# Gated attention with its projections in float32r parts, and the last layer's weights loaded later

**Trace summary.** One profiled execution on the slowest core, in us unless ns is written; L12 is line 12 of the kernel. 1 busy time (PEld: TensorE's weight loads), 2 busy tenths in 40 slices (PEclk: granted clock), 3 DMA queues, 4 the chain that ended last, 5 costly groups with the idle time before them and its releaser, 6 DMA issues. The chain is left out here.

```text
span 3079.5 us, 89598 instructions
## 1 busy us (share of the span) xinstructions
PE 2914.8 (95%) x34642; PEld 2276.4 (74%) x34642; DVE 2223.1 (72%) x5778; ACT 1577.7 (51%) x2906; POOL 1182.6 (38%) x1274
## 2 busy tenths in 40 slices
PE   7999799999998999869997999999998999999978
PEld 6888545555556888747776888888886888888864
DVE  7777666666654666668887777788776788878766
ACT  6777321112114777537774333333335777777756
POOL 6777200000004777554540000000004677777753
PEclk9999899999998999979998999999998999999989
DMA  5000266666551000011111333332330000000001
GB/s 159 19 10 8 70 194 185 180 181 178 168 169 35 12 10 10 2 53 26 26 25 57 112 104 104 104 98 97 104 112 16 12 10 10 8 10 10 10 1 55
DMA packets 110871, 212.03 MB, mean 69 GB/s; under 512 B 18737, under 2 KB 30449, under 8 KB 110194
## 3 DMA queue, kind: packets, MB, share of 16 engines
q1 hardware_dynamic: 110194, 209.03, 23.0%
q10 hardware_dynamic: 512, 0.92, 0.1%
HBM read 198.34 MB, written 5.77 MB: 66 GB/s over the span
## 5 line engine op out<-in xcount | busy, mean ns | idle before, releaser
L384 PE MATMUL ps<-parts 128*128 128x512 f32 (+3 forms) x1568 | 624.2, 398 | 33.0 <-DVE parts L1002 18.6
L385 PE MATMUL ps<-parts 128*128 128x512 f32 (+3 forms) x1568 | 565.6, 361 | 0.0
L386 PE MATMUL ps<-parts 128*128 128x512 f32 (+3 forms) x1568 | 563.8, 360 | 0.0
L318 POOL TENSOR_TENSOR rstd<-mv,eps 128x4 f32<-128x4 f32 x106 | 21.2, 200 | 999.1 <-DVE mv L301 999.1
L1945 ACT ACTIVATE work<-ps 128x512 f32<-128x512 f32 x272 | 162.4, 597 | 443.2 <-PE ps L386 442.9
L384 PEld LDWEIGHTS ps<-parts 128*128 128x128 f32 (+2 forms) x1568 | 299.4, 191 | 105.3 <-ACT work L837 26.3
L582 POOL TENSOR_TENSOR work<-work 128x512 f32<-128x512 f32 x256 | 266.9, 1043 | 275.0 <-DVE work L972 275.0
L386 PEld LDWEIGHTS ps<-parts 128*128 128x128 f32 (+2 forms) x1568 | 299.2, 191 | 46.4
L385 PEld LDWEIGHTS ps<-parts 128*128 128x128 f32 (+2 forms) x1568 | 301.4, 192 | 20.7
L1910 PEld LDWEIGHTS ps<-early,work 128*128 128x128 f32 x2176 | 281.8, 192 | 18.9 <-DVE pause L1999 0.3
L1910 PE MATMUL ps<-early,work 128*128 128x128 f32 x2176 | 288.4, 276 | 0.1
(11 more groups left out here) (296 smaller groups left out, 6074.7 us busy)
## 6 DMA issues: line engine op xcount, KB each, us to landing
work<-gate_rows SPq DMA_DIRECT2D x128, 512.0 KB, 5.6
work<-expert_rows SPq DMA_DIRECT2D x512, 128.0 KB, 3.0
work<-gate_rows SPq DMA_DIRECT2D x128, 256.0 KB, 7.0
work<-in_ctxT SPq DMA_DIRECT2D x72, 192.0 KB, 2.4
out<-x SPq DMA_DIRECT2D x16, 256.0 KB, 2.3
work<-work SPq DMA_DIRECT2D x224, 16.0 KB
work<-work SPq DMA_DIRECT2D x16, 128.0 KB, 2.3
early<-in_l0f_w SPq DMA_DIRECT2D x1, 1536.0 KB
```

The costliest lines, as they stand in the source:

```text
L384: T.matmul(out, lh, rh, start=True, stop=False)
L385: T.matmul(out, lh, rl, start=False, stop=False)
L386: return T.matmul(out, ll, rh, start=False, stop=True)
```

**Old kernel.**

- median time of 3 runs: 3079.76 us (3079.65 to 3083.96)
- the profiled execution: its span: 3079.5 us
- busy share of the span: TensorE, weight load, VectorE, ScalarE, GpSimd: 95%, 74%, 72%, 51%, 38%
- stretch 450 to 600 us, inside the gated attention: TensorE busy: 147.41 of 150 us, granted clock 1.00
- same stretch: VectorE, ScalarE, GpSimd busy: 96.62, 27.45, 11.70 us
- same stretch: DMA engines: 61% busy, 177 GB/s

**Reference program.**

```python
rw = gating(h, sim_matrix, gates)                 # weights of 16 experts for each row, h = layernorm(x)
q = einsum('bte,bted->btd', rw, einsum('btc,ecd->bted', h, q_proj))   # 128 -> 64, k and v likewise
scores = where(causal, einsum('bqd,bkd->bqk', q, k) / sqrt(64), -inf)
attn = einsum('bqk,bkd->bqd', softmax(scores), v)
mixed = attn[:, :, None, :] * rw[..., None]
y = einsum('bted,edc->btc', mixed, o_proj)        # x = x + tanh(g_ffn[0]) * y
```

**Patch.** Each weighted tile is now split into two float32r tiles: ScalarE copies it (`high`), GpSimd subtracts this copy from the tile (`low`). The expert weights are split in the same way once, at the start of the block. A projection of a pair takes ten float32r matmuls in place of four in float32: for each expert three for queries and keys (high x high, low x high, high x low), and two for values, whose high and low weights stand side by side in one 128-column tile. There are two buffers of each part, and two of the weighted tile in place of four. The order of the work on ScalarE, GpSimd and VectorE is rewritten around the splits: `probs` and `take_probs` now stand behind a `high` of the same slot, and `mix` behind the `weight` of its slot. The broadcast weights take the room of the last layer's attention weights, which are loaded during the third layer's attention and no longer at the start; their gain is applied where they are split.

```diff
+    late = c.late = res("late", [P, 4 * 8 * D])
+    for i, (n, parts) in enumerate((("l3_wq", P), ("l3_wk", DC), ("l3_wv", DC + 1), ("l3_wo", P))):
+        c.w[n] = late[0:parts, i * 8 * D:(i + 1) * 8 * D]
...
+        self.others += [(w[n][:, :], d[n]) for n in ("nvcol", "gncol", "nkcol")]
...
-        ve.wait_ge(self.null, 16 * len(self.nulls))
-        V.tensor_scalar(c.w["l3_wq"], c.w["l3_wq"], c.w["gncol"][:, 0:1], None, ALU.mult)
...
+            for n in ("l3_wk", "l3_wq", "l3_wv", "l3_wo"):
+                sp.dma_start(c.w[n], d[n]).then_inc(c.l3_in, 16)
...
-    NP, NW, NHW, NM = NE0 // 2, 4, 4, 4
-    w = c.carve()
+    NP, NW, NHW, NPART, NM = NE0 // 2, 4, 2, 4, 4
+    w, late = c.carve(), c.carve(c.late)
+    spent, raw = c.carve(c.early[:, 0:2 * NHW * GT]), c.carve(c.early[:, 16 * GT // 2:16 * GT // 2 + 6 * GT])
+    r = c.carve(c.parts)
-    hw = [w([2, GT]) for _ in range(NHW)]
-    wide, split = [w([2, GT]) for _ in range(NW)], [w([2, GT]) for _ in range(NM)]
-    qk, kT, v2, vd = w([GT]), w([GT]), w([GT]), w([TG, P])
-    sm, ex, pn, pT = w([TG, P]), w([TG, P]), w([TG, P]), w([TG, P])
+    hw = [spent([2, GT]) for _ in range(NHW)]
+    hwh, hwl = [r([2, GT]) for _ in range(NPART)], [r([2, GT]) for _ in range(NPART)]
+    wqk_high, wqk_low, wv_both = r([NE0, P]), r([NE0, P]), r([NE0, P])
+    wide, split = [late([2, GT]) for _ in range(NW)], [w([2, GT]) for _ in range(NM)]
+    ex, pn, pT = raw([TG, P]), raw([TG, P]), raw([TG, P])
+    qk, kT, v2, vd = raw([GT]), raw([GT]), raw([GT]), w([TG, P])
+    sm = w([TG, P])
...
+            def low(g, p):
+
+                pool.wait_ge(high_ready, g * NP + p + 1)
+                G.tensor_tensor(hwl[p % NPART], hw[p % NHW], hwh[p % NPART].bitcast(FP), ALU.subtract).then_inc(low_ready, 1)
+
+            def weights_low(i):
+                e = HALVES[i]
+                pool.wait_ge(w_high, 2 * i + 1)
+                G.tensor_tensor(wqk_low[:, e, :], weights[:, e, 0:P], wqk_high[:, e, :].bitcast(FP), ALU.subtract).then_inc(w_low, 1)
+                pool.wait_ge(w_high, 2 * i + 2)
+                G.tensor_tensor(wv_both[:, e, DH:P], weights[:, e, P:QKV], wv_both[:, e, 0:DH].bitcast(FP), ALU.subtract).then_inc(w_low, 1)
+            row_norms(0), weights_low(0)
+            norm.rstd(pool, 1), weights_low(1)
+            row_norms(1)
+            for p in range(6):
+                low(0, p)
             norm.rstd(pool, 2)
-            with pool.Fori(0, n - 3) as g:
-                row_norms(g + 2), norm.rstd(pool, g + 3)
-            row_norms(n - 1)
...
+            low(0, 6), low(0, 7), low(1, 0), low(1, 1)
+
+            def body(it):
+                for u in range(2):
+                    g = it * 2 + u
+                    for s in range(NP):
+                        if s == 0 and left(g + 2):
+                            row_norms(g + 2)
+                        if s < NP - 2 and left(g + 1):
+                            low(g + 1, s + 2)
+                        if s >= NP - 2 and left(g + 2):
+                            low(g + 2, s - NP + 2)
+                        if s == 5 and left(g + 3):
+                            norm.rstd(pool, g + 3)
+
+            by_twos_and_two(pool, n // 2, body)
...
-                te.wait_ge(hw_ready, g * NP + p + 1)
+                te.wait_ge(low_ready, g * NP + p + 1)
                 if p == 0:
                     need(te, v2_out, g - 1)
                 for e in range(2):
-                    at = (2 * p + e) * QKV
-                    T.matmul(ps_q[u], c.w["l0f_w"][:, at:at + P], hw[p % NHW][:, e, :], start=(p == 0 and e == 0), stop=(p == NP - 1 and e == 1))
-                for e in range(2):
-                    at = (2 * p + e) * QKV + P
-                    last = T.matmul(ps_v[u][e * DH:(e + 1) * DH, :], c.w["l0f_w"][:, at:at + DH], hw[p % NHW][:, e, :],
-                                    start=(p == 0), stop=(p == NP - 1))
+                    x, head, tail = 2 * p + e, p == 0 and e == 0, p == NP - 1 and e == 1
+                    high, rest = hwh[p % NPART][:, e, :], hwl[p % NPART][:, e, :]
+                    T.matmul(ps_q[u], wqk_high[:, x, :], high, start=head, stop=False)
+                    T.matmul(ps_q[u], wqk_low[:, x, :], high, start=False, stop=False)
+                    T.matmul(ps_q[u], wqk_high[:, x, :], rest, start=False, stop=tail)
+                    T.matmul(ps_v[u], wv_both[:, x, :], high, start=head, stop=False)
+                    last = T.matmul(ps_v[u], wv_both[:, x, :], rest, start=False, stop=tail)
                 last.then_inc(pair_done, 1)
...
+                if p in (0, NP // 2):
+                    te.wait_ge(w_low, 2 + p // 2)
                 if p == 1:
                     te.wait_ge(spec_out, 1)
                 project(0, 0, p)
-                if p == 3:
+                if p == 4:
...
+            def high(g, p):
+
+                act.wait_ge(hw_ready, g * NP + p + 1)
+                if not (isinstance(g, int) and g == 0 and p < NPART):
+                    act.wait_ge(pair_done, g * NP + p - NPART + 1 if p >= NPART else g * NP - (NPART - 1 - p))
+                A.activation(hwh[p % NPART], hw[p % NHW], ACT.Copy).then_inc(high_ready, 1)
+
+            def weights_high(i):
+                e = HALVES[i]
+                A.activation(wqk_high[:, e, :], weights[:, e, 0:P], ACT.Copy).then_inc(w_high, 1)
+                A.activation(wv_both[:, e, 0:DH], weights[:, e, P:QKV], ACT.Copy).then_inc(w_high, 1)
...
             take_hT(0, 0), squares(0)
+            weights_high(0), weights_high(1)
...
-            gate_exp(1), take_gates(1, 1)
+            for p in range(4):
+                high(0, p)
+            gate_exp(1)
+            high(0, 4), high(0, 5)
+            take_gates(1, 1)
+            high(0, 6), high(0, 7), high(1, 0), high(1, 1)
 
             def body(it):
                 for u in range(2):
                     g = it * 2 + u
-                    take_products(g, u)
-                    if left(g + 2):
-                        take_hT(g + 2, u)
-                        squares(g + 2)
-                    take_values(g)
-                    probs(g)
-                    if left(g + 2):
-                        gate_exp(g + 2)
-                    take_probs(g)
-                    if left(g + 2):
-                        take_gates(g + 2, u)
+                    for s in range(NP):
+                        if s == 0:
+                            take_products(g, u)
+                            if left(g + 2):
+                                take_hT(g + 2, u)
+                                squares(g + 2)
+                        if s == 3 and left(g + 2):
+                            gate_exp(g + 2)
+                        if s < NP - 2 and left(g + 1):
+                            high(g + 1, s + 2)
+                        if s >= NP - 2 and left(g + 2):
+                            high(g + 2, s - NP + 2)
+                        if s == 0:
+                            take_values(g)
+                        if s == 2:
+                            probs(g)
+                        if s == 3:
+                            take_probs(g)
+                        if s == 4 and left(g + 2):
+                            take_gates(g + 2, u)
...
-                    ve.wait_ge(pair_done, g * NP + p - NHW + 1 if p >= NHW else g * NP - (NHW - 1 - p))
+                    ve.wait_ge(low_ready, g * NP + p - NHW + 1 if p >= NHW else g * NP - (NHW - 1 - p))
                 V.tensor_tensor(hw[p % NHW], bc(hT[u], 1, 2), wide[p % NW], ALU.mult).then_inc(hw_ready, 1)
...
-            for p in range(NHW):
+            weight(0, 0, 0), weight(0, 0, 1)
+            for p, parts in ((2, (0, 1, 2, 3)), (3, (4, 5, 6)), (4, (7, 8)), (5, (9, 10))):
+                for part in parts:
+                    routing(1, 1, part)
                 weight(0, 0, p)
-            for part in range(11):
-                routing(1, 1, part)
             ve.wait_ge(n2_ready, 2 * TG)
-            norm.vector(ve, 2)
-            for p in range(NHW, NP):
-                weight(0, 0, p)
+            norm.take_moments(ve, 2)
+            weight(0, 0, 6)
+            norm.scale(ve, 2)
+            weight(0, 0, 7)
             weight(1, 1, 0), weight(1, 1, 1)
...
                     for s in range(NP):
-                        if s >= 5:
-                            mix(g, s - 5)
                         if s == 0 and left(g - 1):
                             mix(g - 1, 3)
                         if s < NP - 2 and left(g + 1):
                             weight(g + 1, 1 - u, s + 2)
                         if s >= NP - 2 and left(g + 2):
                             weight(g + 2, u, s - NP + 2)
+                        if s >= 5:
+                            mix(g, s - 5)
```

More of the change, by code:

```diff
@@ L109, in setup @@
     place("l2f_g", [W2N]), place("l2f_u", [W2N]), place("l2f_d", [W2N // P, D])
[L110 to L113, removed]
+    late = c.late = res("late", [P, 4 * 8 * D])
```

(54 more changed lines are left out.)

**After the run.** Change in run time: +2.6%.

| | before | after |
|---|---|---|
| median time | 3079.7 us | 3159.93 us (3156.75 to 3162.96) |
| ratio to before, 95% interval | | 1.0255 (1.0242 to 1.0267) |
| span of the profiled execution | 3079.5 us | 3158.2 us |
| copy of queries, first to last of 16 groups | 391.7 to 929.6 us, one every 35.9 us | 408.9 to 1013.0 us, one every 40.3 us |
| stretch 450 to 900 us: TensorE, VectorE busy | 442.61, 291.16 us | 363.51, 374.12 us |

The kernel became 80 us slower. The queries of the first group are copied 17 us later and each of the 15 steps to the next group takes 4.4 us more, 66 us. Behind the gated attention nothing is lost: from its last copy of queries to the start of the last layer's attention pass 1394.4 us before and 1394.0 us after, so the later load of that layer's weights costs nothing.

A forecast was written before the change was run, and what follows sets the result against it. TensorE was taken to bound the gated attention; 79 us gained on projections, less 37 us for two waits and 4 us for the first group, gave 38 us. Predicted 3042 us, range 3010 to 3068.

The forecast's parts named there:

- A pair's projection falls from 2.92 to 2.3 us: Gated attention on TensorE: ten float32r matmuls replace the float32 projection, 0.62 us less for each of 128 pairs, 79 us.
- A weighted tile passes through a copy of 1.05 us and a subtraction of 2.55 us: Gated attention: ScalarE copy and GpSimd subtraction per weighted tile, estimated from 0.625 and 1.278 us for half the tile.
- Two waits, for the transposed probabilities and for the next group's first projection: Gated attention: 1.5 us more per group at the probabilities, 1.0 us before the next projection; 37 us over 15 groups.
- The first group costs 4 us: First group of the gated attention: no other work hides the splits, costing about 4 us.
- Two buffers of each part let a pair come at most every 3.1 us: Gated attention: limit on pair spacing, mostly hidden by 12 us of other TensorE work per group.
- The strongest other way, 3102 us: In-order ScalarE and GpSimd queues, shared by splits and softmax, cost each group 4 us more; slower was given 0.09.
- The later load of the last layer's weights costs nothing: Last layer's weights, loaded later: taken as nothing, since it moves transfers nothing waits for.

**Why the prediction was wrong.**

The main cause of the slowdown: GpSimd's subtraction, 2.4 us for each of 128 weighted tiles, blocks VectorE. A VectorE operation with two operands in SBUF, or a tensor_scalar, that meets one waits to its end, and the profile counts the wait as busy time of that operation: four 64-column operations of 0.2 us grew to between 1.7 and 2.2 us. VectorE's busy time rose from 291.16 / 450 x 35.9 = 23.2 to 374.12 / 450 x 40.3 = 33.5 us per group. With the subtractions replaced by fills that take as long but read next to nothing, the kernel took 3061.91 us instead of 3159.93, 20 us less than before (3082.03); with such subtractions added to the float32 kernel, which nothing waits for, it took 3178.19 us instead of 3082.03.

The Trainium skill, page "SBUF — State Buffer", section "SBUF: two separate sides", states this as a rule: VectorE and GpSimd share a pair of SBUF ports. When VectorE's operation is in a two-port mode, or has two SBUF inputs against a GpSimd operation that reads SBUF, whichever of the two starts first holds the pair for its whole instruction and the other fully blocks, by the same section. The traces agree: the two-input operations stood still beside the subtraction (2.11 us) and not beside the fill (0.225 us).

Point by point:

- *A pair's projection falls from 2.92 to 2.3 us.* Right at full granted clock, where the ten float32r matmuls start 0.23 us apart. In the changed kernel TensorE stands still for about 6 us in each group, and then the next pair's first five start 0.43 us apart (rows below).
- *A weighted tile passes through a copy of 1.05 us and a subtraction of 2.55 us.* Right in size: 1.06 and 2.39 us. The step that failed is what was made of them: they were counted as latency of a pair alone, on engines with time to spare. What a GpSimd instruction does to VectorE was left out of the sum: the step put it at nothing, and it is 10.3 us of VectorE's time per group.
- *Two waits, for the transposed probabilities and for the next group's first projection, give back 2.5 us of each group's 5 us.* With the fills the sum comes out: the groups come every 33.5 us, and 35.9 - 5 + 2.5 = 33.4. The terms do not quite, so there is some luck in it: TensorE's busy time fell from 35.3 to 31.0 us per group, 4.3 and not 5, and its wait for the probabilities grew from 0.6 to 1.7 us, 1.1 and not 1.5. With the subtractions the groups come every 40.3 us.
- *The first group costs 4 us.* It costs 17 us, and 11 us with the fills. In both runs the first projection starts 8.5 us later than before (365.0 us before, 373.5 after and with the fills), and by the rows the blocking makes 5.7 us of this. The expert weights are split there by GpSimd too, and the fills replaced only the subtractions of the weighted tiles. Two operations of the routing take 2.03 and 1.15 us beside them, against 0.23 and 0.20 before, and four normalisations 4.09 against 1.11 us. The rows are of the changed kernel and then of the run with the fills:

```profile
351.07 2.03 DVE L2527 TENSOR_TENSOR work<-work,l0f_sig 128x64 f32<-128x64 f32 x1
353.13 1.15 DVE L2530 TENSOR_SCALAR work<-work 128x64 f32<-128x64 f32 x1
362.00 4.09 DVE L302 TENSOR_SCALAR hn<-x,mv,rstd 128x128 f32<-128x128 f32 x4 [1.40 <-POOL rstd L312]
```

```profile
362.06 4.09 DVE L302 TENSOR_SCALAR hn<-x,mv,rstd 128x128 f32<-128x128 f32 x4 [1.40 <-POOL rstd L312]
...
361.99 2.34 POOL L2267 TENSOR_TENSOR parts<-early,parts 128x1024 fp32r<-128x1024 f32 x1
364.29 1.26 POOL L2269 TENSOR_TENSOR parts<-early,parts 128x512 fp32r<-128x512 f32 x1
```

- *Two buffers of each part let a pair come at most every 3.1 us.* There are four of each part; two is the number of weighted tiles.
- *The strongest other way, 3102 us: splits and softmax in each other's way in the queues of ScalarE and GpSimd.* The direction came true, not the mechanism: with ScalarE's exponentials and copies put back ahead of the split, and VectorE's product with the attention output ahead of the weighting, the kernel took 3170.69 us. ScalarE and GpSimd were waiting, and VectorE was late.
- *The later load of the last layer's weights costs nothing.* Right: the time from the gated attention's last copy of queries to that layer's attention is 1394.4 us before and 1394.0 us after.

Why 10.3 us more of VectorE's work cost 4.4 us per group against before, and 40.3 - 33.5 = 6.8 us against the fills: before, VectorE had 35.9 - 23.2 = 12.7 us of slack and TensorE set the pace. Now VectorE's own chain does. In one group of the changed kernel it runs from the weighting at 606.53 us to the end of the routing weights at 637.98 us, 31.5 us with 1.24 us of idle time and most of the blocking, and then the way of these weights through TensorE, ScalarE and HBM takes another 9.4 us to the next weighting at 647.36 us. TensorE meanwhile waits for the normalised probabilities, 93.4 us in 16 groups:

```profile
L2608 DVE TENSOR_TENSOR early<-early,work x16: 691/692/722, 428.4 to 1023.7; 128x512 f32<-128x512 f32 x16
...
  PE ps L2344: 93.4, 16
```

This wait has a price of its own. TensorE does nothing from about 629 to 635.23 us; the granted clock is 0.93 from 628 to 632 us and 0.50, the 1.2 GHz level, from 632 to 638 us, and 0.97 from 638 to 642 us. The four transposes behind the wait and the first five matmuls of the next projection run at the lower level:

```profile
635.23 1.12 PE L2344 MATMUL ps<-ident,early 128*128 128x128 f32 x4 [6.17 <-DVE early L2608]
636.00 0.78 PE L2318 MATMUL ps<-parts 128*128 128x512 f32 x1
636.57 0.63 PE L2319 MATMUL ps<-parts 128*128 128x512 f32 x1
637.00 0.63 PE L2320 MATMUL ps<-parts 128*128 128x512 f32 x1
```

From the 0.43 us between these starts against 0.23, and 1.12 us of transposes against 0.66 with the fills, I estimate 1.5 us per group, ahead of the transposition of the routing weights and so a part of the 9.4 us. With the fills the granted clock is 1.00 from 450 to 900 us, against 0.91 in the changed kernel: the lower clock follows from the wait, and no run changed it alone.

The sign was there before the change. In the first layer, beside two GpSimd instructions that read SBUF, VectorE's four normalisations took 2.50 us together, and 1.11 us in the gated attention, where GpSimd had nothing to do beside them:

```profile
8.50 1.27 POOL L576 TENSOR_TENSOR parts<-parts,zero 96x512 fp32r<-96x512 f32 x1
9.74 0.73 POOL L577 TENSOR_TENSOR parts<-parts,zero 96x256 fp32r<-96x256 f32 x1
...
8.56 2.50 DVE L310 TENSOR_SCALAR hn<-x,mv,rstd 128x128 f32<-128x128 f32 x4 [0.31 <-POOL rstd L320]
...
601.80 1.11 DVE L310 TENSOR_SCALAR hn<-x,mv,rstd 128x128 f32 x4
```

What stays open: about 3 of the 8.5 us ahead of the first projection and 3 of the 11 us that the first group loses with the fills, and what the change would take with the low parts computed on an engine other than GpSimd, which was not tried.

**What to carry to other kernels.**

Before work moves to an idle GpSimd, list VectorE's operations that run beside it and count those with two SBUF operands, and its tensor_scalar: each that meets a GpSimd instruction reading SBUF can lose up to that instruction's whole length, so a 0.2 us operation can cost 2.2 us. Look for the loss in the durations of VectorE's rows (before against after, mean against least): here it stood in busy time, not in idle time. When TensorE is made faster, compare the next engine's chain, with its round trips, to the new period, and not its busy share.

**What the runs showed of the hardware.**

- The blocking goes both ways: GpSimd's tensor_scalar on four columns, 0.225 us before, took 1.20 us at 617.81 us, beside a VectorE multiplication of two SBUF tiles that ended at 618.92 us.
- A GpSimd fill, which only writes, left VectorE's two-operand operations alone (0.225 us) but still held up its tensor_scalar: 0.195 us before, 0.53 us in the kernel with fills of 0.95 us, 2.25 us in the one with subtractions of 2.4 us.
- Operations with an operand in PSUM were not delayed: the product with the attention output took 1.214 us before and 1.216 us after.
